# Two graph layers on eight cores: inputs by partition, queries projected in two parts, adjacency cast by DMA

**Profiler page.** One profiled execution on the slowest core, in us unless ns is written; L12 is line 12 of the kernel. 1 busy time (PEld: TensorE's weight loads), 2 busy tenths in 40 slices (PEclk: granted clock), 3 DMA queues, 4 the chain that ended last, 5 costly groups with the idle time before them and its releaser, 6 DMA issues.

```text
span 226.8 us, 4122 instructions; the slowest of 8 cores (219.9 to 226.8 us)
## 1 busy us (share of the span) xinstructions
PE 203.6 (90%) x1504; PEld 141.0 (62%) x1504; DVE 143.0 (63%) x287; ACT 143.4 (63%) x262; POOL 50.8 (22%) x93
## 2 busy tenths in 40 slices
PE   6769965599899999999999999999999998999990
PEld 6134454489657667667756566776755676568890
DVE  0013572347879988887988577888657885052573
ACT  2014651456889979978998677998867697111132
POOL 0020954000001008104103000410380043502043
PEclk9999986969999999999999999999999999999997
DMA  6557799889799780000000000000059900000014
GB/s 113 156 156 211 147 251 245 198 203 207 150 335 245 79 253 12 0 0 3 1 3 3 0 3 0 0 0 3 1 137 273 333 3 1 3 0 0 3 46 139
DMA packets 10595, 22.22 MB, mean 98 GB/s; under 512 B 1872, under 2 KB 5712, under 8 KB 10576
## 3 DMA queue, kind: packets, MB, share of 16 engines
q1 hardware_dynamic: 7408, 13.37, 23.7%
q0 software_dynamic: 2592, 8.39, 13.8%
q10 hardware_dynamic: 576, 0.20, 0.5%
HBM read 12.52 MB, written 1.05 MB: 60 GB/s over the span
## 4 chain that ended last, share of the span: by engine, by line
PE 77%; issue 6%; ACT 5%; DMA 5%; DVE 4%; POOL 1%; SPq 1%; POOLq 0%; DVEq 0%; ACTq 0%
PE turned L690 25%; PE pv L678 14%; PE scores L703 12%; PE scores L712 5%; DMA xT_sb<-xT_dram 5%; PE misc L638 3%; ACT ring L405 3%; PE misc L618 3%; PE turned L638 3%; PE pv L594 3%; PE turned L594 2%; PE pv L608 2%; DVE probsT L524 2%; PE scores L594 2%; ACT probsT L391 1%
## 5 line engine op out<-in xcount | busy, mean ns | idle before, releaser
L504 DVE CUSTOM_DVE_ANT_0 ring<-scores,mask 128x1024 f32<-128x1024 f32 x64 | 77.7, 1214 | 17.0 <-PE scores L703 16.8
L690 PE MATMUL turned<-ident,ring 128*128 128x128 f32 x512 | 80.4, 283 | 3.3 <-ACT probsT L391 2.2
L405 ACT ACTIVATE ring<-ring,low 128x1024 f32<-128x1024 f32 x64 | 73.6, 1150 | 8.5 <-DVE low L504 8.4
L690 PEld LDWEIGHTS turned<-ident,ring 128*128 128x128 f32 x512 | 58.9, 143 | 27.9 <-issue 19.1
L703 PE MATMUL scores<-k_stack,q_stack 128*128 128x512 f32 x128 | 60.8, 490 | 8.2 <-issue 8.0
L391 ACT ACTIVATE probsT<-turned 128x512 f32<-128x512 f32 x64 | 38.1, 596 | 22.1 <-PE turned L690 18.0
L524 DVE COPY probsT<-turned 128x512 f32<-128x512 f32 x47 | 32.4, 690 | 22.6 <-PE turned L690 22.2
L678 PE MATMUL pv<-probsT,v_rows 128*32 128x256 f32 x512 | 34.1, 385 | 0.1
L703 PEld LDWEIGHTS scores<-k_stack,q_stack 128*128 128x128 f32 x128 | 24.6, 198 | 9.7 <-issue 9.0
L678 PEld LDWEIGHTS pv<-probsT,v_rows 128*32 128x32 f32 x512 | 13.6, 109 | 14.9 <-issue 9.2
L277 POOL TENSOR_TENSOR guard<-sums,recip 128x8 f32<-128x8 f32 x8 | 1.7, 207 | 85.6 <-DVE recip L533 85.6
(11 more groups left out here) (95 smaller groups left out, 212.6 us busy)
## 6 DMA issues: line engine op xcount, KB each, us to landing
xT_sb<-adj_dram SPq DMA_DIRECT2D x4, 512.0 KB, 11.0
q_stack<-adjT_dram POOLq DMA_DIRECT2D x4, 512.0 KB, 7.6
k_stack<-adjT_dram POOLq DMA_DIRECT2D x4, 512.0 KB, 11.7
k_stack<-parts SPq DMA_DIRECT2D x12, 128.0 KB, 4.4
k_stack<-k_parts SPq DMA_DIRECT2D x12, 128.0 KB, 2.4
rows<-adj_dram POOLq DMA_DIRECT2D x2, 512.0 KB, 5.7
q_stack<-parts SPq DMA_DIRECT2D x8, 128.0 KB, 5.2
q_stack<-parts POOLq DMA_DIRECT2D x8, 128.0 KB, 5.8
```

Source lines behind the costliest of these rows:

```text
L405: act.activation(ring[:, e % RING, :], ring[:, e % RING, :], ACT.Exp, bias=low[:, e:e + 1], scale=-1.0, accum_out=sums[:, e // OCT % 2, e ...
L504: nc.vector.tensor_tensor_reduce(ring[:, e % RING, :], scores[:, e % 2, :], mask[:, query_tile(e), :], -SCALE, 3e38, ALU.add, ALU.min, low ...
L690: mm = nc.tensor.transpose(turned[j][:, c * P:(c + 1) * P], ring[:, t % RING, k * P:(k + 1) * P], ident[:, :])
```

**Old kernel.**

| | before |
|---|---|
| median of 3 runs (lowest to highest) | 228.16 us (227.78 to 229.71) |
| profiled execution, its own time | 228.79 us |
| span of the profiled core (core 2, the slowest) | 226.8 us |
| spans of the eight cores | 219.9 to 226.8 us |
| TensorE busy | 203.6 us (90%) |
| VectorE busy | 143.0 us (63%) |
| ScalarE busy | 143.4 us (63%) |
| GpSimd busy | 50.8 us (22%) |
| DMA moved | 22.22 MB |
| chain that ended last: TensorE, issue, ScalarE, DMA | 77%, 6%, 5%, 5% |

**Reference program.**

```python
q, k, v = (split_heads(x @ W.T + b) for W, b in ((Wq, bq), (Wk, bk), (Wv, bv)))   # 8 heads of 32
scores = einsum('bhqd,bhkd->bhqk', q, k) / sqrt(32)
scores = where(adj == 0, -inf, scores)
attn = einsum('bhqk,bhkd->bhqd', softmax(scores), v) @ Wo.T + bo
x = layernorm(x + attn)
mi, mj = x @ Wi.T, x @ Wj.T
deg = adj.sum(axis=1)
x = layernorm(x + deg[:, None] * (mi + b) + adj @ mj)
```

**Change tried.** The host lays inputs out by partition, and the weights of keys and queries come in one tensor, a load for each group of four heads; half of the transposed input is loaded from the queue of ScalarE. Of the queries, columns 0 to 255 are projected and stacked first; columns 256 to 1023 are projected in steps 2, 4, 6 and 9 of the loop and stacked behind all the heads. The adjacency is cast to the mask's type by GpSimd's DMAs, and the degree is taken from the mask in place. GpSimd issues four instead of three of each head's first copies, and waits for Sync's copies of two heads before.

```diff
-QK_PIECES = tuple((kind, g, half) for g in range(G) for kind in "kq" for half in range(2))
+QUARTER = 2 * P
+EARLY = ((0, HALF), (HALF, N), (0, QUARTER))
+LATE = ((QUARTER, HALF), (HALF, N))
+QK_PIECES = tuple((kind, g, *cols) for g in range(G) for kind, cols in zip("kkq", EARLY))
+Q_PIECES = tuple(("q", g, *cols) for g in range(G) for cols in LATE)
-POOL_STACKS = (1, 4, 6)
-ADJ_STEPS = (None, None, 11, 13, 26, 29, 34, 44)
+Q_STEPS = (2, 4, 6, 9)
+POOL_STACKS = (1, 3, 5, 7)
+POOL_LATE = (1, 3)
+POOL_AHEAD = 2
+ADJ_AFTER = {3: 2, 5: 3}
+DEGREE_STEPS = (None, None, 11, 13, 26, 29, 34, 44)
...
-        piece_banks = [misc, pv, turned[0], turned[1], scores[:, 1, 0:HALF], scores[:, 1, HALF:N], misc, pv]
-        v_banks = [misc, pv, misc, pv]
+        piece_banks = [misc, pv, turned[0], turned[1], scores[:, 1, 0:HALF], scores[:, 1, HALF:N]]
+        v_banks, q_banks = [misc] * len(V_PIECES), [pv, pv, pv, misc]
...
-        def stack(eng, by_pool):
+        def stack(eng, by_pool, after_head):
+            landed = pool_stacked if by_pool else sp_stacked
             for g in range(G):
                 for h in range(HG):
+                    n = HG * g + h
+                    if by_pool and n >= POOL_AHEAD:
+                        eng.wait_ge(sp_stacked[(n - POOL_AHEAD) // HG][(n - POOL_AHEAD) % HG], (2 * STACKS - len(POOL_STACKS)) * 16)
...
-                            dst, made = (q_stack[g], 4) if kind == "q" else (k_stack[g], 2)
+                            dst, made, end = (q_stack[g], 3, QUARTER) if kind == "q" else (k_stack[g], 2, N)
                             if h == 0:
-                                eng.wait_ge(lo_made, 4 * g + made)
-                            eng.dma_start(dst[j * DH:(j + 1) * DH, h, :].bitcast(F32), part[h * DH:(h + 1) * DH, :].bitcast(F32)).then_inc(landed, 16)
+                                eng.wait_ge(lo_made, 3 * g + made)
+                            eng.dma_start(dst[j * DH:(j + 1) * DH, h, 0:end].bitcast(F32), part[h * DH:(h + 1) * DH, 0:end].bitcast(F32)).then_inc(landed[g][h], 16)
+                    after_head(n)
+
+        def stack_late(eng, by_pool):
+            landed = pool_late if by_pool else sp_late
+            for g in range(G):
+                eng.wait_ge(q_lo_made, len(LATE) * (g + 1))
+                for h in range(HG):
+                    for j, part in enumerate(stack_parts("q", g)):
+                        if (j in POOL_LATE) == by_pool:
+                            eng.dma_start(q_stack[g][j * DH:(j + 1) * DH, h, QUARTER:N].bitcast(F32), part[h * DH:(h + 1) * DH, QUARTER:N].bitcast(F32)).then_inc(landed[g][h], 16)
...
         @block.sync
...
+            load(wqk_sb[:, 0, :, :, :], wqk[:, 0, :, :, :], wqk_in[0])
+            load(xT_sb[:, 1, :, :], xT[:, 1, :, :], xT_in[1])
+            load(wqk_sb[:, 1, :, :, :], wqk[:, 1, :, :, :], wqk_in[1])
+            load(wv_sb[:, :, :], wvT, wv_in)
+            stack(sp, False, lambda n: None)
+            stack_late(sp, False)
+            load(rows[:, :, :], x, x_in)
...
         @block.gpsimd
...
-            pool.wait_ge(xT_in[DC], 16)
-            for t in range(2):
-                pool.dma_start(adj_places[t], adj[t * P:(t + 1) * P, :]).then_inc(adj_in[t], 16)
+            def load_adj(t):
+                pool.dma_start(mask[:, t, :], adj[t * P:(t + 1) * P, :]).then_inc(adj_in[t], 16)
...
+            for t in range(2):
+                pool.wait_ge(xT_in[t], 16)
+                load_adj(t)
+            def adj_after(n):
+                if n in ADJ_AFTER:
+                    load_adj(ADJ_AFTER[n])
+            stack(pool, True, adj_after)
+            stack_late(pool, True)
+            for t in range(4, NT):
+                load_adj(t)
...
         @block.scalar
...
+            act.dma_start(xT_sb[:, 0, :, :], xT[:, 0, :, :]).then_inc(xT_in[0], 16)
+            act.dma_start(bqk_sb[:, :, :], bqk).then_inc(bias_in, 16)
...
-                act.activation(mask[:, t, :], adj_places[t], ACT.Copy, accum_out=deg[:, t:t + 1]).then_inc(deg_made, 1)
+                act.activation(mask[:, t, :], mask[:, t, :], ACT.Copy, accum_out=deg[:, t:t + 1]).then_inc(deg_made, 1)
...
         @block.tensor
...
+            def project_late(i):
+                pe.wait_ge(*((lo_made, 2) if i == 0 else (v_kept, len(V_PIECES)) if q_banks[i] is misc else (q_lo_made, i)))
+                project(q_banks[i], *Q_PIECES[i]).then_inc(q_made, 1)
...
-                        pe.wait_ge(lo_made, 6)
+                        pe.wait_ge(lo_made, len(QK_PIECES))
+                    if u >= G * OCT and u < 2 * G * OCT and u % 2 == 0:
+                        wait_late(pe, g, h)
...
+                if u in Q_STEPS:
+                    project_late(Q_STEPS.index(u))
```

More of the change, by code:

```diff
@@ L71, in query_tile, with gnn_layers @@
     return 2 * (u // (2 * OCT)) + u % 2
-def gnn_layers(nc, x, xT, adj, adjT, ident_in, wqT, bq, wkT, bk, wvT, bv, woT, bo, wijT, bias, out):
+def gnn_layers(nc, x, xT, adj, adjT, ident_in, wqk, bqk, wvT, bv, woT, bo, wijT, bias, out):
     with ExitStack() as ctx:
@@ L91, in gnn_layers @@
         attnT = sb("attnT", [P, 2, G, 2 * P])
-        xT_sb = sb("xT_sb", [P, DC, N])
+        xT_sb = sb("xT_sb", [P, 2, DC, HALF])
         rows = sb("rows", [P, NT, D])
@@ L98, in gnn_layers @@
         k_parts1 = sb("k_parts1", [P, 2, N], F32R)
-        wq_sb, wk_sb, wv_sb, wo_sb = (sb(f"w{n}_sb", [P, DC, D]) for n in "qkvo")
-        bq_sb, bk_sb = (sb(n, [P, G]) for n in ("bq_sb", "bk_sb"))
+        wqk_sb = sb("wqk_sb", [P, G, 2, DC, P])
+        wv_sb, wo_sb = (sb(f"w{n}_sb", [P, DC, D]) for n in "vo")
+        bqk_sb = sb("bqk_sb", [P, G, 2])
         bv_sb, bo_sb, bias_sb = (sb(n, [P, D]) for n in ("bv_sb", "bo_sb", "bias_sb"))
@@ L128, in gnn_layers @@
         edges = [(q_stack, k_stack)[t // HG][0][:, t % HG, :] for t in range(NT)]
-        rows_int = rows[:, :, :].bitcast(I32).rearrange("p (c t) d -> p c (t d)", c=2)
-        adj_places = [rows_int[:, 0, :], rows_int[:, 1, :]] + [xT_sb[:, c, :].bitcast(I32) for c in range(DC)]
-        adj_places += [k_parts1[:, c, :].bitcast(I32) for c in range(2)] + adj_places[2:4]
         agg = [scores[:, t // 4, t % 4 * D:(t % 4 + 1) * D] for t in range(NT - 1)] + [pv[:, 0:D]]
         agg_pairs = [scores[:, p // 2, p % 2 * HALF:(p % 2 + 1) * HALF].rearrange("p (t n) -> p t n", t=2) for p in range(PAIRS)]
-        piece_banks = [misc, pv, turned[0], turned[1], scores[:, 1, 0:HALF], scores[:, 1, HALF:N], misc, pv]
-        v_banks = [misc, pv, misc, pv]
+        piece_banks = [misc, pv, turned[0], turned[1], scores[:, 1, 0:HALF], scores[:, 1, HALF:N]]
+        v_banks, q_banks = [misc] * len(V_PIECES), [pv, pv, pv, misc]
         mlp_banks = [misc] * (NT - 4) + [turned[t % 2] for t in range(4)]
@@ L152, in stack_parts, with part_of, bias_of @@
             return (high, less, high, less) if kind == "q" else (high, high, less, less)
[L154 to L160, removed]
+        def part_of(kind, g, first, end):
+            return hi[kind, g][:, first:end], lo[kind, g][:, first:end]
+        def bias_of(kind, g):
+            return bqk_sb[:, g, "kq".index(kind):"kq".index(kind) + 1]
+        wqk_in, bias_in, wv_in, ident_in_sem = [sem(f"wqk_in{g}") for g in range(G)], sem("bias_in"), sem("wv_in"), sem("ident_landed")
+        xT_in = [sem(f"xT_in{i}") for i in range(2)]
         adj_in = [sem(f"adj_in{t}") for t in range(NT)]
@@ L164, in gnn_layers @@
         pool_stacked = [[sem(f"pool_stacked{g}{h}") for h in range(HG)] for g in range(G)]
+        sp_late = [[sem(f"sp_late{g}{h}") for h in range(HG)] for g in range(G)]
+        pool_late = [[sem(f"pool_late{g}{h}") for h in range(HG)] for g in range(G)]
         edges_in = [sem(f"edges_in{t}") for t in range(NT)]
@@ L169, in gnn_layers @@
         qk_made, hi_made, lo_made, v_made, v_kept = sem("qk_made"), sem("hi_made"), sem("lo_made"), sem("v_made"), sem("v_kept")
+        q_made, q_hi_made, q_lo_made = sem("q_made"), sem("q_hi_made"), sem("q_lo_made")
         scored, lowered, probs_made = sem("scored"), sem("lowered"), sem("probs_made")
@@ L186, in kept @@
                     "x1T": (x1T_kept, i + 1), "mlp": (own_made, i + 1)}[kind]
-        def stack(eng, by_pool):
+        def stack(eng, by_pool, after_head):
+            landed = pool_stacked if by_pool else sp_stacked
             for g in range(G):
                 for h in range(HG):
+                    n = HG * g + h
+                    if by_pool and n >= POOL_AHEAD:
+                        eng.wait_ge(sp_stacked[(n - POOL_AHEAD) // HG][(n - POOL_AHEAD) % HG], (2 * STACKS - len(POOL_STACKS)) * 16)
                     copies = [(kind, j, part) for kind in "kq" for j, part in enumerate(stack_parts(kind, g))]
-                    for n, (kind, j, part) in enumerate(copies):
-                        if (n in POOL_STACKS) == by_pool:
-                            dst, made = (q_stack[g], 4) if kind == "q" else (k_stack[g], 2)
```

(155 more changed lines are left out.)

**Outcome.** The edit saved 3.6% of the run time.

The changed kernel takes 219.53 us (median of four runs, 218.45 to 221.21) against 228.44 us of the kernel before in the same comparison: a ratio of 0.9644, 95% interval 0.9600 to 0.9687. It is 8.9 us faster.

A forecast was written before the change was run, and what follows sets the result against it. Bound first by input loads and projections, then by head-stacking copies. Inputs near 10 us, first score 19.4, eleven units 26.7 plus about 4 put unit 11 near 50, 13 us earlier; 228.2 - 13 gives 215 us, range 208 to 222.

The forecast's parts named there:

- main mechanism: Ahead of the first score 5 instead of 8 half-width projections; ahead of each head 640 KB instead of 1 MB of copies.
- The sum to the first product with the values: From kernel start to unit 11: that product comes near 50 us instead of 62.84, 13 us earlier.
- The first score: After inputs and leading projections: 15 us from inputs to score become 9.4, so it comes near 19.4 us.
- The eleven units after it: Loop up to unit 11: 26.7 us at 2.4 a unit, and about 4 us more for projections moved in.
- The earlier inputs: At the kernel's start: the last half of the inputs comes at about 10 us instead of 13.
- Everything behind it keeps its pace: From unit 11 to the end: nothing slows, so 228.2 - 13 gives 215 us.
- The way to the other side: First octets: GpSimd late to divisors, some 8 us wait each, units 16 to 31 held up; about 233 us; slower 0.10.

**Why the prediction was right, and which steps missed.**

The forecast was 215 us (208 to 222) with 0.84 for faster; measured were 219.53 us. Direction and main mechanism were right; the gain was put at 13 us and is 8.9. Below, a unit is one head with 128 queries, eight units are an octet, and the first product with the values comes in the step of unit 11, that of the second octet in the step of unit 19.

**Main cause.** The loop's first 16 units need copies of all eight heads, and the DMA engines were nearly full while they ran (share 0.88 to 1.02 in the stretches from 30 to 75 us before the change). The change takes 384 KB of 1 MB of copies per head out of the way of those units, and moves three of eight projections from ahead of the first score into them. With all query columns put back in front, everything else of the change left in, the kernel took 229.23 us where the kernel before took 227.70 on the same chip: without the split of the queries nothing of the gain is left. The Trainium skill, "DMA: Bandwidth & Descriptors", section "Issuing engines are not separate DMA queues", says that transfers from all issuing engines run on the same 16 DMA engines. The trace agrees: in that run, with Sync and GpSimd both issuing, the DMA share was 1.03 in the ten microseconds in which TensorE began a wait of 4.45 us for a head. One of this head's query copies took 11.3 us to land, and TensorE went on when it had.

**The sum to the first product with the values held, but by two misses that cancel.** It was forecast near 50 us and came at 49.45 on the slowest core. The first score was forecast at 19.4 us and came at 21.86: the projection of the second half of the inputs began 2.0 us later than forecast (next paragraph), and the stretch from there to the score, put at five eighths of 15 us, or 9.4, took 9.9. That this fits is partly luck: the projections ended at 19.3 us, and TensorE then stood idle for 2.58 us until the first head's query copies landed, a wait that the count of projections doesn't hold. The eleven units after it were forecast at 30.7 us and took 27.6. Their pace of 2.4 us a unit was read from 17.0 us of the kernel before in which the granted clock was 0.57 for the first 3.9 us (near the lower of its two levels, 1.2 and 2.4 GHz) and TensorE idle for 0.7; in the changed kernel it was 0.61 for the first 4.1 of 27.6 us and 1.00 from there on, with 0.2 us idle.

**The earlier inputs were overrated.** Three microseconds were put on them: the second half at 10 us instead of 13. It had landed by 9.92 us, when GpSimd issued a transfer that waits for it. But the first half came only just before 8.43 us, and its projections went ahead, so the second half was used from 11.98 us on instead of 13.05: 1.1 us earlier. With the row layout put back alone the kernel took 220.70 us, 0.9673 of the kernel before where the change took 0.9644, and the two intervals overlap. The Trainium skill, "DMA: Bandwidth & Descriptors", section "Specifications", puts the smallest transfer for full line rate at 512 bytes; the trace agrees so far that runs of 512 bytes to 2 KB cost no time that can be separated.

**"Everything behind it keeps its pace" is the step that failed.** Of the 13.3 us won at the first product, 3.5 were given back by the end of the span, nearly all by two things behind that product. The forecast looked at the scores that need the moved copies, from unit 16 on, and for the last four heads from unit 24 on; it didn't look at what overwrites the copies' source. VectorE's first attention output writes the tile that holds the low part of late queries, and waits for their last copies: TensorE stood still 1.0 to 1.3 us on four of eight cores, the slowest two among them; with that low part in another tile the distance to the second octet's first product went from 17.9 to 16.7 us on the slowest core, as before the change, though that kernel's 218.99 us isn't separated from 219.53. And GpSimd's drain at the end, the closing instruction of its program, grew from 3.46 to 5.91 us, because GpSimd issues 64 transfers instead of 34; with 30 tiny ones more it grew by the same 2.45 us, to 8.36. It ended 0.5 us behind Sync's end before and 2.7 us behind it now. The forecast counted GpSimd's transfers, but only as work ahead of its first divisors (the reciprocals of the softmax sums). The last microsecond is between the profiled executions, 9.9 us apart, and the medians, 8.9 apart.

**The way to the other side**, 233 us, was GpSimd coming late to those divisors, so that the first octets wait for it. It didn't: on the slowest core its last adjacency transfer was issued by 54.96 us, and it then waited 0.98 us for VectorE's reciprocal before the first guarded divisor at 56.34 us. The margin is about a microsecond.

Not tried: the casting transfers, or the merged loads and ScalarE's queue, taken back with the split in place, so a small share of theirs in the gain isn't excluded. And with the query columns back in front, GpSimd's last four adjacency transfers start in the stretch of the 4.45 us, so a part of that wait may be theirs.

**What to carry to other kernels.**

Where a loop waits for copies, order them by the iteration that first needs each column, and project only that much ahead; here the split of the queries carried the 9 us, and the layout of the inputs 0.7 us or so, not separated from nothing. Mark progress behind the last of the waits (here the second octet's first product), since an earlier mark can improve while the wait only moves behind it: with whole queries in front the first product came 8.0 us earlier than before the change, and the second octet's only 1.05 us. Look at the end of the program too: work that is off the path in the middle can come back there, as GpSimd's drain did.

**What the runs showed of the hardware.**

GpSimd's drain at the end of the program grows with the number of DMA transfers that it issued: 34 (before), 48 (whole queries in front), 64 (the change) and 94 transfers (30 more) gave 3.46, 4.61, 5.91 and 8.36 us, the same within 0.01 us on all cores of a run. Each step is 0.082 us a transfer, whether of 32 bytes or of 32 to 256 KB; the 30 tiny ones had landed before. Extending that line gives an estimate of 0.7 us for none. Before the change 0.5 us of the drain stood behind Sync's end, so from there on each further transfer adds to the time: 30 more took the span from 217.0 to 219.6 us.

A stall can also cost clock: with whole queries in front, the granted TensorE clock was 0.77 of full speed from 60 to 75 us, behind a wait of 4.45 us, a mean of its levels of 1.2 and 2.4 GHz (0.50 from 61 to 65 us, 1.00 from 70 on); with the split, where the one stall was of 1.21 us, it was 1.00 in the same stretch.
